# Windowed attention scores in one round of 64x32 tiles instead of a 64-wide and a 32-wide round

## The chip, the core and the metric

The kernel runs on one core of a Trainium2 chip. The core has five engines with queues of their own: TensorE (PE, matrix products; its weight loads are listed as PEld), VectorE (DVE), ScalarE (ACT), GpSimd (POOL) and SyncE (SP, which issues transfers here). The metric is the device time of one execution, in microseconds.

## The reference

The input has 16 blocks of 128 tokens by 128 features. A gated cross attention comes first; after it six layers, each with a windowed self attention and a gated MLP. The change touches the scores of the windowed attention alone. There are 16 heads of 64 features and windows of 32 tokens; the 32 queries of a window see the keys of their own window and of the one before it, so 64 keys:

```python
bq = q.reshape(b, h, nw, w, d)
bk2, bv2 = (look(bk), look(bv))        # the window before and the own one: 64 keys
mask = (it < jb) | (it > jb + w) | (jb == -1)
sim = jnp.einsum('bhwie,bhwje->bhwij', bq, bk2) * QK_SCALE
sim = jnp.where(mask, -jnp.finfo(sim.dtype).max, sim)
attn = jax.nn.softmax(sim, -1)
out = jnp.einsum('bhwij,bhwje->bhwie', attn, bv2)
```

The first window has no keys before it; there the mask covers what the 64 slots hold too much.

## The kernel before, in words

The stack of layers works on one block of 128 tokens after another: 16 blocks by 6 layers are 96 turns. A body of the main loop, `body(q)`, holds two turns in a fixed order written out by hand for each engine, with pieces of up to seven turns at once: `on(q, -1)` is a piece of turn 2q-1, `on(q, 0)` of turn 2q, and so on. So a body has two score phases, `scores(q, -1)` and `scores(q, 0)`. Between the engines semaphores count what is filled, read and copied.

For one turn PE makes q, k and v (`product`, `product_v`, line 1450) into two PSUM banks taken by turns; ACT squares q and k (line 700), DVE multiplies them with the rotary tables (lines 1074 and 1076) and POOL adds the two products (lines 509 and 516). Each bank is free for its next use when both ACT and DVE have read it. PE turns q and k around (line 1431), ACT copies them to qT and kT (line 711), and then come the scores.

`scores` (line 1471) first writes the mask into two banks with one matmul each (line 1475; the bank `bank_s[0]` is for the even heads, `bank_s[1]` for the odd ones). Then it adds the products, 64 columns for each head of a bank. A pair of heads lies in partitions 0 to 63 (s=0) and 64 to 127 (s=1) of qT and kT. SEGMENTS (line 1469) cuts the 128 queries into a piece of 64 and two of 32: the first two windows can share their 64 keys, 0 to 63. The first round does the piece of 64 for all eight pairs of heads, as tiles of 64 rows by 64 columns of the array; the second round does the two pieces of 32, as tiles of 64 by 32. Each f32 matmul of the program shows as two records of matmul and two of weight load in the trace.

Behind the scores DVE takes the row maxima (line 1094) and negates them (1102), ACT takes the exponentials (727), DVE divides by the sums (1114, 1116), PE turns the result around (1431), DVE copies it (pT, line 1109), and `attend` (lines 1499 and 1507) multiplies with v into the one bank `bank_o`, which ACT copies out (line 744) before the next `attend` may start. `project` (1520) follows.

The MLP of an earlier pair of turns is spread between: `mlp_in` (1546), the gelu on ACT (767), three gates on DVE (1159), `mlp_out` (1559). The two banks of q, k and v also take two thirds of the MLP's first product, so a gate must have read such a bank before the next `product` goes into it.

PE's order around the first phase of a body is: a third of `mlp_in`, turn probs, `scores(q, -1)`, a third of `mlp_in`, turn x, the last third, `attend`, products q and k. Around the second phase: `product` k, turn probs, turn x, `scores(q, 0)`, `attend`, `project`, `product` q.

Of the kernel before, what the change touches and what calls it, by code (L numbers as in the profile page):

```python
# [23 lines left out]
P = 128  # L24
MASKED = -1e30
LN_EPS = 1e-5
WINDOW = 32


def gated_stack(nc, x_in, ctx_in, mask_in, g_x, g_f, w_src, b_src, w_tgt, b_tgt, w_out, b_out,  # L30
# [8 lines left out]
    G = INNER // 512  # L39
    PG = HG // 2  # L40
# [8 lines left out]
    SLOTS = 2 * WINDOW  # L49
# [5 lines left out]
    with ExitStack() as ctx:  # L55
        def sb(name, shape, dt=F32):
            return ctx.enter_context(nc.sbuf_tensor(name, shape, dt))
# [82 lines left out]
        qT = sb("qT", [P, G, PG, P])  # L140
        kT = sb("kT", [P, G, PG, P])
# [23 lines left out]
        bank_s, bank_a, bank_t, bank_o, bank_c = bank[0:2], bank[2:4], bank[4:6], bank[6], bank[7]  # L165
# [1092 lines left out]
        def _(pe):  # L1258
# [20 lines left out]
            for i, w in enumerate((wo_n[:, :], wu_n[:, 0, :], wu_n[:, 1, :])):  # L1279
                ins = pe.transpose(bank_m[0][:, P * i:P * (i + 1)], w, ident[:, :])  # L1280
# [3 lines left out]
            for n, at_row, size in [(NB, ROW["mask"], T), (L, ROW["lng"], D), (L, ROW["lnb"], D)] + \  # L1284
                    [(L, ROW["b1"] + FI * i + P * c, FS[c]) for i in range(2) for c in range(FC)]:
                ins = pe.transpose(bank_m[1][0:size, at_col:at_col + n], rows[0:n, at_row:at_row + size], ident[0:n, 0:n])
# [147 lines left out]
            def all_copied(names, q, d):  # L1434
                for b, n in TR.latest(names, q, d):
                    pe.wait_ge(T_copied[b], TR.after(n, q, d))
# [32 lines left out]
            SEGMENTS = [(slice(0, 64), slice(0, 64)), (slice(64, 96), slice(32, 96)), (slice(96, 128), slice(64, 128))]  # L1469

            def scores(q, d):
                all_copied(["q0", "q1", "k0", "k1"], q, d)
                pe.wait_ge(s_smask, 1)
                for s in range(2):
                    pe.matmul(bank_s[s][:, :], ident_b[:, :], smask[:, :], start=True, stop=False, skip_group_check=True)  # L1475
                for segments in (SEGMENTS[:1], SEGMENTS[1:]):
                    for g in range(G):
                        for p in range(PG):
                            c = SLOTS * (PG * g + p)
                            for queries, keys in segments:  # L1480
                                for s in range(2):
                                    r = slice(64 * s, 64 * s + 64)
                                    ins = pe.matmul(bank_s[s][queries, c:c + SLOTS], qT[r, g, p, queries], kT[r, g, p, keys],  # L1483
                                                    start=False, stop=(g == G - 1 and p == PG - 1), skip_group_check=True)
                ins.then_inc(S_filled, 1)

            def turn_probs(q, d, g):
# [75 lines left out]
            def body(q):  # L1563
# [4 lines left out]
                if on(q, -1):  # L1568
                    scores(q, -1)
# [46 lines left out]
                if on(q, 0):  # L1616
                    scores(q, 0)
# [81 lines left out]
```

## Time and profile before

| | before |
|---|---|
| median of three runs | 2023.2 us (2023.15 to 2024.15) |
| the profiled execution's own time | 2023.0 us |
| its span, first to last instruction | 2021.2 us |
| PE busy | 1915.5 us, 95% |
| DVE, ACT, POOL busy | 78%, 76%, 72% |
| chain of work that ended last | PE 64%, DVE 17%, issue 15% |
| mean granted TensorE clock | 0.979 |

Times in the rows are microseconds from the start of the span. In the main loop the granted clock is 1.00 throughout. A busy PE is not a PE at its peak: overlapping matmuls count once, and a record lasts longer than the step to the next. An operation that waits for something shows idle time before it, with the engine and line that released it behind an arrow.

### The profile page before, as it was taken

To read this page: it belongs to the slowest core of one execution; us is meant where nothing else is said; L and a number is where in the kernel's file an instruction comes from. 1 tells how busy PE (TensorE), PEld (TensorE's weight loads), DVE (VectorE), ACT (ScalarE), POOL (GpSimd) and SP (SyncE) were. 2 spreads that over 40 slices of the span, in tenths; PEclk is the share of its full clock that TensorE was granted. 3 is DMA by queue.
4 is the path that set the end of the run, shared out by engine and by line. 5 is a ranking of instruction groups with operands and counts; after the bars stand their busy time and mean duration, and the time that the engine had idled before them with its cause. 6 is when DMAs were issued, how large, how long until landed. Compare 5 with 4: busy or idle time off the path is not lost.

```text
span 2021.2 us, 71901 instructions
## 1 busy us (share of the span) xinstructions
PE 1915.5 (95%) x26260; PEld 1433.6 (71%) x26260; DVE 1573.1 (78%) x3205; ACT 1538.4 (76%) x5067; POOL 1449.7 (72%) x1094
## 2 busy tenths in 40 slices
PE   4886999999999999999999999999999999999996
PEld 3663777777777777777777777777777777777775
DVE  3885778878878878878778778778878778788883
ACT  2544788888788888878878878878878878878874
POOL 1004877878878778778778778778778778778781
PEclk9887999999999999999999999999999999999998
DMA  5000110112111011111011111011111011111011
GB/s 156 12 0 11 33 31 24 31 31 62 42 31 27 25 39 54 42 31 31 21 42 52 42 31 31 21 42 52 42 31 31 21 48 45 42 31 31 21 34 32
DMA packets 53457, 73.53 MB, mean 36 GB/s; under 512 B 9216, under 2 KB 22682, under 8 KB 53280
## 3 DMA queue, kind: packets, MB, share of 16 engines
q1 hardware_dynamic: 52236, 71.66, 12.9%
q10 hardware_dynamic: 1172, 1.21, 0.2%
q8 instruction: 31, 0.51, 0.1%
q14 instruction: 18, 0.15, 0.0%
HBM read 21.46 MB, written 1.05 MB: 11 GB/s over the span
## 4 chain that ended last, share of the span: by engine, by line
PE 64%; DVE 17%; issue 15%; ACT 2%; POOL 1%; DVEq 0%; ACTq 0%; POOLq 0%
PE bank L1450 15%; PE bank L1507 14%; PE bank L1431 10%; PE bank L1483 10%; PE bank L1546 6%; PE bank L1520 6%; DVE rope_u L1076 4%; DVE ss L1085 3%; DVE xn L1150 2%; PE bank L1475 2%; DVE rope_t L1074 2%; DVE probs L1116 2%; ACT sq L700 1%; DVE st L1135 1%; DVE pT L1109 1%
## 5 line engine op out<-in xcount | busy, mean ns | idle before, releaser
L727 ACT ACTIVATE probs<-bank,nb,rs 128x64 f32<-128x64 f32 x1536 | 604.6, 437 | 4.7 <-DVE nb L1102 4.1
L1450 PE MATMUL bank<-wqkv,xsT 128*128 128x512 f32 x1152 | 587.4, 612 | 19.3 <-ACT sq L700 13.2
L509 POOL TENSOR_TENSOR qr<-rope_t,rope_u 128x512 f32<-128x512 f32 x192 | 249.8, 1301 | 217.7 <-ACT sq L700 217.7
L1074 DVE TENSOR_TENSOR rope_t<-bank,tabs 128x512 f32<-128x512 f32 x384 | 263.0, 685 | 163.4 <-PE bank L1450 162.7
L727 ACT ACTIVATION_READ_ACCUMULATOR probs<-bank,nb,rs 128x1 f32 x1536 | 367.3, 239 | 0.0
L521 POOL TENSOR_TENSOR rs<-ss,neghalf 128x8 f32<-128x8 f32 x192 | 315.7, 1644 | 56.5 <-DVE ss L1088 51.0
L516 POOL TENSOR_TENSOR k<-rope_t,rope_u 128x512 f32<-128x512 f32 x192 | 280.8, 1463 | 65.1 <-ACT sq L700 65.1
L533 POOL TENSOR_TENSOR rs<-ss,neghalf 128x8 f32<-128x8 f32 x192 | 314.9, 1640 | 0.0
L700 ACT ACTIVATE sq<-bank 128x512 f32<-128x512 f32 x384 | 231.5, 604 | 101.5 <-DVE rope_u L1076 94.4
L1507 PE MATMUL bank<-pT,xp 64*64 64x64 f32 (+1 forms) x3072 | 306.5, 227 | 0.0
L1507 PE MATMUL bank<-pT,xpT 64*64 64x32 f32 (+1 forms) x6144 | 303.8, 217 | 0.0
L1507 PEld LDWEIGHTS bank<-pT,xpT 64*64 64x64 f32 x6144 | 282.5, 135 | 0.0
L1520 PEld LDWEIGHTS bank<-wo,oT 128*128 128x128 f32 x1536 | 211.9, 192 | 94.5 <-issue 70.5
L1450 PEld LDWEIGHTS bank<-wqkv,xsT 128*128 128x128 f32 x1152 | 186.2, 192 | 114.2 <-issue 73.9
L1507 PEld LDWEIGHTS bank<-pT,xp 64*64 64x64 f32 x3072 | 249.0, 135 | 18.9 <-issue 10.6
L1076 DVE TENSOR_TENSOR rope_u<-bank,tabs 128x512 f32<-128x512 f32 x384 | 260.5, 678 | 0.0
L1085 DVE TENSOR_REDUCE ss<-sq 128x16 f32<-128x1024 f32 x192 | 233.1, 1214 | 14.9 <-ACT sq L700 2.2
L1520 PE MATMUL bank<-wo,oT 128*128 128x128 f32 x1536 | 231.8, 279 | 0.6 <-issue 0.6
L527 POOL TENSOR_TENSOR kr<-k,rs 128x512 f32<-128x512 f32 x192 | 200.1, 1042 | 29.4 <-POOL rs L521 27.8
L1483 PEld LDWEIGHTS bank<-kT,qT 64*32 64x32 f32 (+1 forms) x9216 | 186.9, 116 | 47.2 <-issue 40.8
L1116 DVE TENSOR_TENSOR probs<-probs,prec 128x512 f32<-128x512 f32 x192 | 206.8, 1077 | 6.6
L1483 PE MATMUL bank<-kT,qT 64*32 64x64 f32 (+1 forms) x9216 | 208.9, 219 | 0.0
(151 smaller groups left out, 3187.1 us busy)
## 6 DMA issues: line engine op xcount, KB each, us to landing
xpT<-xp SPq DMA_DIRECT2D x384, 128.0 KB, 2.4
wqkv<-in_L_ffn_Wqkv SPq DMA_DIRECT2D x36, 256.0 KB, 2.9
wo<-in_L_ffn_Wo SPq DMA_DIRECT2D x6, 512.0 KB, 3.6
ctx_g<-in_ctx SPq DMA_DIRECT2D x4, 512.0 KB, 3.9
w<-in_L_ffn_W SPq DMA_DIRECT2D x6, 341.0 KB, 2.9
mask_r<-in_mask_BxS_fk ACTq DMA_DIRECT2D x1, 1024.0 KB
out<-x SPq DMA_DIRECT2D x4, 256.0 KB, 2.8
w<-in_L_ffn_W SPq DMA_DIRECT2D x6, 128.0 KB
```

What stands on the lines that cost most here:

```text
L516: pool.tensor_tensor(k0[:, :], tc_[:, 1, :], uc[:, 1, :], ALU.add).then_inc(summed, 1)
L521: pool.tensor_tensor(rs[:, par, g, 1, :], ss[:, g, 1, :], neghalf[:, :], ALU.pow).then_inc(k_norm, 1)
L533: pool.tensor_tensor(rs[:, par, g, 0, :], ss[:, g, 0, :], neghalf[:, :], ALU.pow).then_inc(q_norm, 1)
L700: act.activation(sq[:, w, :], bank_a[b][:, :], ACT.Square).then_inc(A_read[b], 1)
L727: ins = act.activation(probs[:, g, p, s, :], bank_s[s][:, c:c + SLOTS], ACT.Exp, bias=nb[:, g, p, s:s + 1], scale=rs[:, par, g, 0, h:h + 1 ...
L1074: dve.tensor_tensor(tc_[:, w, :].rearrange("p (h d) -> p h d", d=HD), src.rearrange("p (h d) -> p h d", d=HD), tabs[:, 2 * w, ds(layer, 1) ...
L1076: dve.tensor_tensor(uc[:, w, :].rearrange("p (h s d) -> p h s d", s=2, d=HD // 2), src.rearrange("p (h s d) -> p h s d", s=2, d=HD // 2)[: ...
L1085: dve.tensor_reduce(ss0[:, :, :], sq[:, :, :].rearrange("p w (h d) -> p w h d", d=HD), AX_X, ALU.add).then_inc(ss_sum, 1)
L1450: pe.matmul(bank_a[b][:, :], xsT[:, d % 2, :], rhs, start=True, stop=True).then_inc(A_filled[b], 1)
L1483: ins = pe.matmul(bank_s[s][queries, c:c + SLOTS], qT[r, g, p, queries], kT[r, g, p, keys], start=False, stop=(g == G - 1 and p == PG - 1) ...
L1507: ins = pe.matmul(bank_o[r, P * p + queries.start:P * p + queries.stop], rows[s][i][:, c:c + HD], pT[r, g, p, queries], start=True, stop=True)
L1520: ins = pe.matmul(bank_c[:, D * i:D * (i + 1)], oT[:, i, c, :], wo[:, c, :], start=(c == 0), stop=(c == n - 1))
```

## The change

The two rounds become one. The 128 queries are cut into four windows of 32, each with its 64 keys (the first window takes keys 0 to 63, as the second does), and for each pair of heads the four windows and two heads stand next to each other in the program: eight tiles of 64 by 32, which together cover the array. The mask, the sums and the layout of the result stay the same. The number of matmuls in the program grows from 48 to 64 in each phase.

```diff
-                for segments in (SEGMENTS[:1], SEGMENTS[1:]):
-                    for g in range(G):
-                        for p in range(PG):
-                            c = SLOTS * (PG * g + p)
-                            for queries, keys in segments:
-                                for s in range(2):
-                                    r = slice(64 * s, 64 * s + 64)
-                                    ins = pe.matmul(bank_s[s][queries, c:c + SLOTS], qT[r, g, p, queries], kT[r, g, p, keys],
-                                                    start=False, stop=(g == G - 1 and p == PG - 1), skip_group_check=True)
+                for g in range(G):
+                    for p in range(PG):
+                        c = SLOTS * (PG * g + p)
+                        for i in range(P // WINDOW):
+                            queries, first = slice(WINDOW * i, WINDOW * i + WINDOW), WINDOW * max(i - 1, 0)
+                            for s in range(2):
+                                r = slice(64 * s, 64 * s + 64)
+                                ins = pe.matmul(bank_s[s][queries, c:c + SLOTS], qT[r, g, p, queries], kT[r, g, p, first:first + SLOTS],
+                                                start=False, stop=(g == G - 1 and p == PG - 1), skip_group_check=True)
```

On PE, around the second phase of the loop's body, the program of before reads as follows (line, operation, result and operands, size; `probs` and `xc` are the transposes ahead, `smask` the mask, L1495 and L1499 the start of `attend`):

```order
L1431 MATMUL bank<-ident,probs 128x128 x4
L1439 REGISTER_ALU
L1431 MATMUL bank<-ident,xc 128x128
L1475 MATMUL bank<-smask,ident_b 128x512 x2
L1483 MATMUL bank<-kT,qT 64x64 x16
L1483 MATMUL bank<-kT,qT 32x64 x32
L1495 REGISTER_ALU
L1499 MATMUL bank<-ident_b 128x1
```

and the changed program in the same place:

```order
L1431 MATMUL bank<-ident,probs 128x128 x4
L1439 REGISTER_ALU
L1431 MATMUL bank<-ident,xc 128x128
L1475 MATMUL bank<-smask,ident_b 128x512 x2
L1483 MATMUL bank<-kT,qT 32x64 x64
L1495 REGISTER_ALU
L1499 MATMUL bank<-ident_b 128x1
```

Sixteen matmuls of one form and thirty-two of another became sixty-four of one; nothing else moved on PE, and the other engines' programs are the same.

## Rows read from the trace of the kernel before

**Rows 1.** The page: PE's busy time, and the chain that ended last by engine.

```profile
PE 1915.5 (95%) x26260; PEld 1433.6 (71%) x26260; DVE 1573.1 (78%) x3205; ACT 1538.4 (76%) x5067; POOL 1449.7 (72%) x1094
...
PE 64%; DVE 17%; issue 15%; ACT 2%; POOL 1%; DVEq 0%; ACTq 0%; POOLq 0%
```

**Rows 2.** Groups by line and form: tile, moving shape, count; busy us, mean ns.

```profile
L1483 PE MATMUL bank<-kT,qT 64*64 64x64 f32 x3072 | 110.2, 221 | 0.0
L1483 PE MATMUL bank<-kT,qT 64*32 64x64 f32 x6144 | 105.4, 218 | 0.0
L1483 PEld LDWEIGHTS bank<-kT,qT 64*64 64x64 f32 x3072 | 97.0, 134 | 40.8 <-issue 40.8
L1483 PEld LDWEIGHTS bank<-kT,qT 64*32 64x32 f32 x6144 | 89.9, 107 | 6.5
L1475 PE MATMUL bank<-smask,ident_b 128*128 128x512 bf16 x192 | 57.2, 380 | 0.3 <-ACT kT L711 0.3
```

**Rows 3.** Line 1483 by stretches of one phase: its two rounds.

```profile
core 0: us, PE busy (x) PEld busy (x), PEclk, DMA share, GB/s
1018.82:1019.90 1.08, 1.08 (x33) 1.01 (x33) 1.00 0.68 192
1019.90:1020.92 1.02, 1.02 (x68) 0.93 (x64) 1.00 0.00 0
```

**Rows 4.** PE's timeline over one body: start, duration, line, operation, idle before.

```profile
1037.10 2.18 PE L1483 MATMUL bank<-kT,qT 64*64 64x64 f32 x96
...
1042.76 1.98 PE L1450 MATMUL bank<-wqkv,xsT 128*128 128x512 f32 x4
...
1056.51 2.18 PE L1483 MATMUL bank<-kT,qT 64*64 64x64 f32 x96
1058.62 0.18 PE L1499 MATMUL bank<-ident_b 128*128 128x1 bf16 x1
...
1070.55 0.44 PE L1431 MATMUL bank<-ident,xn 128*128 128x128 f32 x2 [0.22 <-DVE pT L1109]
...
1074.76 2.17 PE L1483 MATMUL bank<-kT,qT 64*64 64x64 f32 x96
```

**Rows 5.** PE's timeline in the cross attention, line 1357; columns as in rows 4.

```profile
67.40 0.65 PE L1357 MATMUL bank<-xpT,xv 128*32 128x128 f32 x16
```

**Rows 6.** DVE's timeline in the same body.

```profile
1039.13 0.59 DVE L1088 TENSOR_SCALAR ss<-ss 128x16 f32<-128x16 f32 x1
1039.64 1.27 DVE L1094 TENSOR_REDUCE mx<-bank 128x8 f32<-128x512 f32 x2
...
1041.32 0.48 DVE L1159 SCALAR_TENSOR_TENSOR uT<-bank,b1c,uT 128x256 f32<-128x256 f32 x1
...
1053.05 0.69 DVE L1116 TENSOR_TENSOR probs<-probs,prec 128x512 f32<-128x512 f32 x1
...
1056.36 0.68 DVE L1076 TENSOR_TENSOR rope_u<-bank,tabs 128x512 f32<-128x512 f32 x1
...
1060.51 0.18 DVE L1102 SCALAR_TENSOR_TENSOR nb<-mx,rs 128x16 f32<-128x16 f32 x1
...
1065.01 1.45 DVE L1116 TENSOR_TENSOR probs<-probs,prec 128x512 f32<-128x512 f32 x1
...
1069.82 0.68 DVE L1109 COPY pT<-bank 128x512 f32<-128x512 f32 x1
```

**Rows 7.** POOL's timeline in the same body.

```profile
1038.38 1.31 POOL L516 TENSOR_TENSOR k<-rope_t,rope_u 128x512 f32<-128x512 f32 x1
...
1064.62 1.29 POOL L509 TENSOR_TENSOR qr<-rope_t,rope_u 128x512 f32<-128x512 f32 x1 [0.89 <-ACT sq L700]
```

**Rows 8.** ACT's timeline in the same body.

```profile
1057.08 0.60 ACT L700 ACTIVATE sq<-bank 128x512 f32<-128x512 f32 x1 [1.21 <-DVE rope_u L1076]
1057.57 0.59 ACT L744 ACTIVATE oT<-bank 128x512 f32<-128x512 f32 x1
...
1060.85 0.40 ACT L727 ACTIVATE probs<-bank,nb,rs 128x64 f32<-128x64 f32 x1
...
1063.90 1.26 ACT L700 ACTIVATE sq<-bank 128x512 f32<-128x512 f32 x2
```

## The prediction

> **What bounds the kernel now.** I read the page first: PE is busy 95% of the span, the other three engines 72 to 78%, and the chain of work that ended last lies on PE for 64% and on DVE for 17% [rows 1]. Then the groups by line, which show the two forms that the scores have today [rows 2], the stretches of one score phase [rows 3], and one body of the main loop on PE from the timeline [rows 4]. A body holds two score phases, starting at 1037.10 and 1056.51, and the next body's first is at 1074.76: 37.66 us a body. Each phase starts 96 matmul records (two for each f32 matmul of the program) and holds PE for about 2.10 us, and nothing overlaps it on PE. PE stalls in a body almost nowhere; the visible one is 0.22 us ahead of the transposes of xn, behind the copy of pT on DVE [rows 4]. So the phases are on the path, but what runs beside them on DVE, ACT and POOL decides how much of a shorter phase comes back. That is the question of this change.
>
> **The phase itself.** The 64-wide round takes 1.08 us for 32 records, two abreast: 16 steps of 67 ns. The 32-wide round takes 1.02 us for 64 records, four abreast: 16 steps of 64 ns [rows 3]. The step does not depend on how many tiles stand abreast, two or four, since each tile streams the same 64 columns. The change drops the 64-wide round (1.08 us with the turn from one tile form to the other in it) and widens the other to 16 steps with eight abreast. At the same step that is 1.02 us; I add 0.03 us for four more starts at the ends and take 1.05 us for the phase, 1.05 us less than now. The two mask matmuls ahead (L1475) stay. The bounds of this step, eight abreast being nowhere in the trace: from below, every start at the pace of the 64-wide round, 1.08/32 = 34 ns, so 128 x 34 = 4.3 us, 2.2 us a phase lost. From above, 1.05 us gained. That all four column strips of the array can stream side by side at all is shown by the cross attention: 16 records of 128x32 tiles over 128 columns in 0.65 us from the first start to the last end [rows 5], 41 ns each, where one after another, at twice the step of 64 columns, they would take over 2 us. So I take the upper end, by the step that stayed the same from two to four abreast.
>
> The Trainium skill ("TensorE: Matmul & The Clock Gate", section "Wait — 56ns, not 53.3ns?") says that starts of consecutive matmuls never come closer than about 25 ns, however small they are. By that rule 128 starts would take 3.2 us, an estimate, and the change would be slower by about 1.1 us a phase. This trace disagrees already: 64 starts in 1.02 us are 16 ns apart [rows 3], so the rule cannot hold across tiles, but it stays in the slower rival.
>
> **What the first phase gives back (1037.10).** Everything behind it on PE could move up by 1.05 us until something else is late. The next product (the four records at 1042.76) writes the bank from which the first gate of the MLP reads. Three gates run on DVE from 1041.32; the first takes 0.48 us and ends at 1041.80 [rows 6]. From the end of a DVE operation to the PE instruction it releases it is 0.05 us (pT ends at 1069.82 + 0.68 = 1070.50, the xn transposes start at 1070.55 [rows 4, 6]); so the product cannot start before about 1041.86, and the cap is 1042.76 - 1041.86 = 0.90 us. The gates don't move with the phase: they stand behind the row maxima (1039.64) and these behind the small ss operation, which took 0.59 us and ended at 1039.72, just as POOL's sum k ended (1038.38 + 1.31 = 1039.69) [rows 6, 7]. The maxima need the scores too, but these end at 1037.10 + 2.18 = 1039.28, before that. The gelu that the first gate needs follows the MLP matmuls and moves with PE. So 0.90 of 1.05 us; the cover is 0.15 us, and a phase that gains less than 0.90 gives all of it back. Behind the product, DVE had been idle for its result, ACT and POOL wait on DVE and PE, so all of them move by 0.90.
>
> **What the second phase gives back (1056.51).** Behind it comes attend, whose first instruction (L1499, 1058.62) waits for the single output bank to be copied out by ACT. That copy (1057.57 + 0.59) ends at 1058.16; it follows the square at 1057.08, which waits for rope_u at 1056.36 [rows 6, 8], and that for a product ahead of the phase. So attend moves by 1058.62 - 1058.22 = 0.40 us at most. Nor does this arrive: the chain goes on over DVE. There the scaling of probs at 1065.01 takes 1.45 us, against 0.69 us at 1053.05: it ends 0.55 us after POOL's sum qr (1064.62 + 1.29 = 1065.91), as if it had only begun with POOL done [rows 6, 7]. That sum waits for the square at 1063.90 on ACT, behind eight exponentials from 1060.85 [rows 8], and these wait for the negated maxima, which end at 1060.51 + 0.18 = 1060.69 [rows 6] and rest on the same square at 1057.08, not on the phase. The exponentials can therefore move by about 1060.85 - 1060.75 = 0.10 us, POOL and the scaling behind them too, then pT and the xn transposes at 1070.55. The second phase gives 0.10 us.
>
> **The sum.** 0.90 + 0.10 = 1.00 us a body. 192 mask matmuls, two a phase, are 96 phases [rows 2]; 48 pairs x 1.00 = 48 us, the few bodies of the ramps counted like the others. The profiled execution took 2023.0 us for its span of 2021.2; 2023.0 - 48 = 1975. The median of the runs is 2023.2, 0.2 above the profiled one, so I leave it at 1975.
>
> **The rivals.**
> (1) The scaling on DVE comes first. If attend moves by 0.40, the scaling stands ready at 1065.01 - 0.40 = 1064.61 (in the old times) and POOL's sum at 1064.62 - 0.10 = 1064.52. 0.09 us decide. If DVE is first, 0.40 stays: 1.30 us a body, 62 us, 1961. Against it: POOL is ahead by my reading.
> (2) Nothing else is late: 2 x 1.05 x 48 = 101 us, 1922. For it speaks only that PE leads the chain; three rows above speak against.
> (3) Strips take turns at loading weights. A load of 64 columns lasts 134 ns, of 32 columns 107 [rows 2], so 32 columns cost 27 ns; four strips of one row half in turn are 108 ns, which fits into the steps seen so far (two strips a half, 54 of 64 ns). Then the phase is 16 x 0.108 + 0.12 for its ends = 1.85 us, 0.25 gained; 0.25 + 0.10 a body, 17 us, 2006.
> (4) The starts are already at their limit: 128 at 16 ns are 2.04 us, and nothing changes, 2023 or 6 us below it.
> (5) Slower: PE's own front puts out starts more slowly when each goes to another of eight tiles. It sits in all 96 phases, on PE, which leads the chain, so it counts in full; it turns the sign above 2.10/128 = 16.4 ns a start. Midway between the two paces of the trace (16 and 34 ns) 128 starts are 3.2 us, 1.1 us more than now, 106 us in all: 2129. For it: the 64-wide round's 34 ns. Against it: that pace is set by two tiles that are both occupied, not by the front.
>
> **How the numbers follow.** Forecast 0.52, (1) 0.15, (2) 0.04, (3) 0.13, (4) 0.08, (5) 0.08. A difference of 0.2%, 4 us, is about what a measurement of this kernel can tell from none. Faster is the forecast with (1), (2) and (3), 0.84; same is (4), 0.08; slower is (5), 0.08. The range leaves out (2), (4) and (5), 0.20: from 1955, a little below (1), to 2012, a little above (3). The forecast's own range is 1966 to 1985, 0.2 us a body to either side.
>
> **What would show it.** In the profile after: one form of scores, 128 records a phase in about 1.05 us (3 and 5 would show 1.85 or over 2.1). A body of 36.7 us instead of 37.66. PE idle ahead of the product behind the first gate, released by DVE uT; PE idle ahead of L1499 for some 0.6 us, released by ACT oT, and 0.5 instead of 0.22 us ahead of the xn transposes; the scaling of probs in the second half still 1.4 us long, ending about 0.55 us behind POOL's qr. A body of 36.3 with that scaling at 0.7 us would be (1). The prediction is wrong if the phase does not come out near 1.05 us, or if the row maxima or the negated maxima turn out to have waited for the scores: then the caps of 0.90 and 0.10 are too low.

## The result, and the profile after

The changed kernel takes 2004.2 us (median of four runs, 2003.8 to 2009.7); the kernel before took 2023.7 us beside it (four runs, 2023.2 to 2025.3). The ratio is 0.991 (95% interval 0.989 to 0.993). That is 19.5 us faster where 48 were forecast: the sign is right, and the size is two fifths of it.

First the page of the kernel after: busy time of each engine, the chain that ended last by engine, and the groups of line 1483.

```profile
PE 1866.8 (93%) x29236; PEld 1376.9 (69%) x29332; DVE 1554.0 (77%) x3205; ACT 1534.0 (76%) x5067; POOL 1452.7 (72%) x1094
...
PE 58%; DVE 19%; issue 18%; ACT 3%; POOL 1%; DVEq 1%; ACTq 0%; POOLq 0%
...
L1483 PE MATMUL bank<-kT,qT 64*32 64x64 f32 x12288 | 143.0, 225 | 2.0 <-issue 2.0
L1483 PEld LDWEIGHTS bank<-kT,qT 64*32 64x32 f32 x12288 | 127.1, 105 | 42.6 <-issue 42.6
```

Against [rows 1] PE is busy for 49 us less, and in the chain its share falls while DVE, ACT and "issue" grow: part of the time given back on PE has become waits. The two forms of [rows 2] are one: 12,288 records, 128 in each of 96 phases. The mean of a record is as it was (225 against 218 to 221 ns); a record's length says nothing of the step to the next.

The next rows are PE's timeline over one body of the kernel after (start, duration, line, operation, idle before), and answer to [rows 4].

```profile
1034.47 1.48 PE L1483 MATMUL bank<-kT,qT 64*32 64x64 f32 x128
1035.88 1.13 PE L1546 MATMUL bank<-xnT,w 128*128 128x256 f32 x4
...
1039.44 1.98 PE L1450 MATMUL bank<-wqkv,xsT 128*128 128x512 f32 x4
...
1053.18 1.48 PE L1483 MATMUL bank<-kT,qT 64*32 64x64 f32 x128
1054.97 0.17 PE L1499 MATMUL bank<-ident_b 128*128 128x1 bf16 x1 [0.30 <-ACT oT L744]
...
1067.13 0.44 PE L1431 MATMUL bank<-ident,xn 128*128 128x128 f32 x2 [0.40 <-DVE pT L1109]
1067.40 0.17 PE L1499 MATMUL bank<-ident_b 128*128 128x1 bf16 x1
...
1069.09 0.65 PE L1431 MATMUL bank<-ident,kr 128*128 128x128 f32 x4
1069.83 1.09 PE L1546 MATMUL bank<-xnT,w 128*85 128x256 f32 x4
...
1071.72 0.29 PE L1483 MATMUL bank<-kT,qT 64*32 64x64 f32 x8
```

The body is 1071.72 - 1034.47 = 37.25 us, 0.41 less than before; 48 x 0.41 = 19.7 us, close to the 19.5 us by which the medians differ. Cut at the same instructions as [rows 4], it divides so:

| stretch on PE | before | after | gained |
|---|---|---|---|
| first scores to product (L1450) | 5.66 | 4.97 | 0.69 |
| product to second scores | 13.75 | 13.74 | 0.01 |
| second scores to transposes of xn | 14.04 | 13.95 | 0.09 |
| transposes of xn to next scores | 4.21 | 4.59 | -0.38 |
| body | 37.66 | 37.25 | 0.41 |

Three things are to be read from it. A phase takes 1.41 us (from its first start to the next instruction, 1035.88 - 1034.47) where 1.05 was forecast. Of the first phase's 0.69 us all comes back, of the second's 0.09. And a stretch that the prediction never looked at, from the transposes of xn to the body's end, lost 0.38 us.

**Inside the phase.** Weight loads of line 1483 on PE, from the timelines of two stretches of that first phase, then of the whole phase with the load of the next stage:

```profile
1034.46 0.38 PEld L1483 LDWEIGHTS bank<-kT,qT 64*32 64x32 f32 x34 [0.42 <-issue]
...
1034.74 1.05 PEld L1483 LDWEIGHTS bank<-kT,qT 64*32 64x32 f32 x95
...
1034.46 1.32 PEld L1483 LDWEIGHTS bank<-kT,qT 64*32 64x32 f32 x128 [0.42 <-issue]
1035.88 0.19 PEld L1546 LDWEIGHTS bank<-xnT,w 128*128 128x128 f32 x1
```

The same whole phase in the kernel before, the one at 1037.10 of [rows 4]:

```profile
1037.10 2.01 PEld L1483 LDWEIGHTS bank<-kT,qT 64*64 64x64 f32 x96 [0.42 <-issue]
1039.20 0.19 PEld L1546 LDWEIGHTS bank<-xnT,w 128*128 128x128 f32 x1
```

The loads end at 1034.46 + 1.32 = 1035.78 and one lasts about 0.10 us, so all 128 start within 1.22 us. From the last start to the next stage it is 0.20 us more. This end belongs to the old phase too: its last load starts at about 1037.10 + 2.01 - 0.11 = 1039.00, 0.20 us before 1039.20.

The starts of the single records in the trace divide the 1.22 us further. The first 33 loads start within 0.20 us, 6 ns apart. Then come two pauses, of 79 and 56 ns, and later two of 34 and 33 ns, 0.20 us together. Outside these pauses the loads behind the first 33 start 9.0 ns apart, 0.82 us in all. In the old second round four loads stand 54 ns from the next four.

**At the body's end.** Here DVE scales the probabilities (L1116) while POOL works out kr (L527). First the kernel before, then the kernel after, from the timelines of DVE and POOL:

```profile
1070.72 0.20 DVE L1114 RECIPROCAL prec<-probs_sum 128x8 f32<-128x8 f32 x1 [0.23 <-ACT probs L727]
1070.96 1.46 DVE L1116 TENSOR_TENSOR probs<-probs,prec 128x512 f32<-128x512 f32 x1
...
1070.83 1.04 POOL L527 TENSOR_TENSOR kr<-k,rs 128x512 f32<-128x512 f32 x1 [0.16 <-POOL rs L521]
```

```profile
1067.12 0.20 DVE L1114 RECIPROCAL prec<-probs_sum 128x8 f32<-128x8 f32 x1
1067.36 0.69 DVE L1116 TENSOR_TENSOR probs<-probs,prec 128x512 f32<-128x512 f32 x1
...
1067.40 1.56 POOL L527 TENSOR_TENSOR kr<-k,rs 128x512 f32<-128x512 f32 x1 [0.16 <-POOL rs L521]
```

Before, kr starts 0.13 us ahead of the scaling, and the scaling takes 1.46 us instead of 0.69; nobody on PE is late for it. After, the scaling starts 0.04 us ahead, takes 0.69, and kr takes 1.56 us instead of 1.04. It is done at 1068.96, and the transposes of kr on PE follow at 1069.09, 1.69 us behind L1499 of `attend` where it was 1.61; from there to L1546 it is 0.74 us (before 0.50) and from L1546 to the transposes of probs 0.93 (before 0.86).

### The profile page after: what moved, and what is told of

It reads as the page before. It is cut to its first block, busy times and chain, and to the rows that moved or that the text cites. A ratio compares the mean times of both kernels' runs of the same rounds, so it can differ in the third digit from the quotient of the medians.

```text
span 2007.9 us, 77949 instructions
## 1 busy us (share of the span) xinstructions
PE 1866.8 (93%) x29236; PEld 1376.9 (69%) x29332; DVE 1554.0 (77%) x3205; ACT 1534.0 (76%) x5067; POOL 1452.7 (72%) x1094
## 3 DMA queue, kind: packets, MB, share of 16 engines
HBM read 21.46 MB, written 1.05 MB: 11 GB/s over the span
## 4 chain that ended last, share of the span: by engine, by line
PE 58%; DVE 19%; issue 18%; ACT 3%; POOL 1%; DVEq 1%; ACTq 0%; POOLq 0%
PE bank L1450 16%; PE bank L1507 14%; PE bank L1431 10%; PE bank L1546 7%; PE bank L1520 6%; DVE rope_u L1076 5%; PE bank L1483 3%; DVE ss L1085 3%; DVE xn L1150 2%; DVE rope_t L1074 2%; ACT sq L700 2%; DVE probs L1116 1%; ACT oT L744 1%; DVE st L1135 1%; DVE pT L1109 1%
## 5 line engine op out<-in xcount | busy, mean ns | idle before, releaser
L1450 PE MATMUL bank<-wqkv,xsT 128*128 128x512 f32 x1152 | 589.5, 614 | 21.7 <-ACT sq L700 13.1
L727 ACT ACTIVATION_READ_ACCUMULATOR probs<-bank,nb,rs 128x1 f32 x1536 | 382.2, 249 | 0.0
L1074 DVE TENSOR_TENSOR rope_t<-bank,tabs 128x512 f32<-128x512 f32 x384 | 263.7, 687 | 135.8 <-PE bank L1450 135.0
L1507 PE MATMUL bank<-pT,xp 64*64 64x32 f32 (+1 forms) x3072 | 306.8, 228 | 0.0
L700 ACT ACTIVATE sq<-bank 128x512 f32<-128x512 f32 x384 | 221.5, 609 | 97.6 <-DVE rope_u L1076 97.4
L1450 PEld LDWEIGHTS bank<-wqkv,xsT 128*128 128x128 f32 x1152 | 187.0, 192 | 116.5 <-issue 74.9
L527 POOL TENSOR_TENSOR kr<-k,rs 128x512 f32<-128x512 f32 x192 | 221.7, 1155 | 29.4 <-POOL rs L521 27.8
L1116 DVE TENSOR_TENSOR probs<-probs,prec 128x512 f32<-128x512 f32 x192 | 179.7, 936 | 6.6
L711 ACT ACTIVATE kT<-bank 128x512 f32<-128x512 f32 x192 | 118.3, 616 | 85.3 <-PE bank L1431 85.3
L744 ACT ACTIVATE oT<-bank 128x512 f32<-128x512 f32 x192 | 116.3, 606 | 76.3 <-PE bank L1507 76.3
```

The lines of the kernel that those rows point to most:

```text
L700: act.activation(sq[:, w, :], bank_a[b][:, :], ACT.Square).then_inc(A_read[b], 1)
L727: ins = act.activation(probs[:, g, p, s, :], bank_s[s][:, c:c + SLOTS], ACT.Exp, bias=nb[:, g, p, s:s + 1], scale=rs[:, par, g, 0, h:h + 1 ...
L1074: dve.tensor_tensor(tc_[:, w, :].rearrange("p (h d) -> p h d", d=HD), src.rearrange("p (h d) -> p h d", d=HD), tabs[:, 2 * w, ds(layer, 1) ...
L1450: pe.matmul(bank_a[b][:, :], xsT[:, d % 2, :], rhs, start=True, stop=True).then_inc(A_filled[b], 1)
L1507: ins = pe.matmul(bank_o[r, P * p + queries.start:P * p + queries.stop], rows[s][i][:, c:c + HD], pT[r, g, p, queries], start=True, stop=True)
```

## The experiments

Theory R, formed from these rows: the phases give 0.69 and 0.09 us, and the loss of 0.38 comes from the change of order between the scaling and kr. Theory F: the phase is 1.41 us because PE's front hands out score matmuls no faster once what stood ready is used up, however few columns each streams. The rivals stand with each run.

**One phase alone (two kernels).** The new round in one of a body's two phases, the two old rounds in the other; `d % 2 == 1` is the first phase. The second kernel has `d % 2 == 0`.

```diff
-                for segments in (SEGMENTS[:1], SEGMENTS[1:]):
+                if d % 2 == 1:
...
+                else:
+                    for segments in (SEGMENTS[:1], SEGMENTS[1:]):
```

> The eight-abreast round only in the first phase of a body (the scores of turn 2q-1); the second phase keeps its two rounds. In the changed kernel the first phase is 0.69 us shorter, and my reading is that all of it comes back, while the second phase gives 0.1 us and, at the end of the body, flips the order of POOL's kr and DVE's scaling of probs, which costs 0.38 us. Theory R (the flip): with the second phase as before nothing flips, the body is 37.66 - 0.69 = 36.97 us and the time about 2023 - 33 = 1990 us, faster than the changed kernel. Theory L (the longer program of the loop costs at its back edge, whatever the order on POOL and DVE): about half the loss stays, body 37.16, about 1999 us. Theory P (the first phase gives only a part): 2004 us or more.

> The eight-abreast round only in the second phase of a body. Theory R: the phase is 0.69 us shorter, attend moves up by 0.3 us, the xn transposes by 0.1 us; if the flip at the end of the body comes with it, 0.38 us are lost, so the body is 37.66 - 0.10 + 0.38 = 37.94 us and the time about 2036 us, slower than before; without the flip 37.56 us and about 2018 us. Theory L: 37.75 us, about 2027 us. If the second phase gave its 0.69 us back: about 1990 us.

The first phase alone: 1990.7 us (1988.8 to 1995.9), ratio 0.983 (0.981 to 0.986). PE's timeline (line 1494 holds the old rounds, 1484 the new one):

```profile
1005.55 2.18 PE L1494 MATMUL bank<-kT,qT 64*64 64x64 f32 x96
...
1019.62 0.44 PE L1431 MATMUL bank<-ident,xn 128*128 128x128 f32 x2 [0.25 <-DVE pT L1109]
...
1023.83 1.48 PE L1484 MATMUL bank<-kT,qT 64*32 64x64 f32 x128
...
1042.55 1.67 PE L1494 MATMUL bank<-kT,qT 64*64 64x64 f32 x59
```

The body is 1042.55 - 1005.55 = 37.00 us, 0.66 less than before, and the end from xn to the scores is 1023.83 - 1019.62 = 4.21, as before: half of the change is worth more than all of it. The second phase alone: 2036.7 us (2034.5 to 2041.2), ratio 1.005 (1.003 to 1.007), slower than before, with a body of 37.96 us and 4.59 us from xn to the scores (1046.36 to 1050.95). R told both within 0.03 us a body; that the second phase is where the loss comes from is shown.

**Kr ahead of the scaling.** The changed kernel, with one pair of steps on DVE exchanged at the body's end, so that the scaling comes 1.2 us later and POOL's kr always starts first.

```diff
-                if on(q, 0):
-                    normalise(q, 0, 1)
...
+                if on(q, 0):
+                    normalise(q, 0, 1)
```

> The changed kernel with one exchange on DVE at the end of the body: the two rotary products of the next q come ahead of the scaling of probs, not behind it, so that POOL's kr starts first. Theory R: kr takes 1.04 us again instead of 1.56, the turn of k behind it is handed out in time, PE's jump back is hidden under attend, and the body is 37.25 - 0.38 = 36.87 us, about 1986 us. Theory L: the loss at the jump back stays, body 37.25 us and 2004 us.

1988.6 us (1986.7 to 1992.6), ratio 0.982 (0.980 to 0.984); the body is 1006.28 to 1043.17, 36.89 us. POOL's timeline of this kernel, at the body's end:

```profile
1020.51 1.04 POOL L527 TENSOR_TENSOR kr<-k,rs 128x512 f32<-128x512 f32 x1 [0.16 <-POOL rs L521]
```

Kr is back to 1.04 us, the stretch behind xn to 4.21 (1020.24 to 1024.45), and the 0.38 us are returned. An order that nothing in the change touches was worth 0.9% of the time (ratio 0.982 against 0.991).

**Half the columns.** To see what the phase's 1.41 us are made of: every score matmul of the changed kernel streams 32 key columns instead of 64, which leaves out half of the scores.

```diff
-  pe.matmul(bank_s[s][queries, c:c + SLOTS], qT[r, g, p, queries], kT[r, g, p, first:first + SLOTS],
+  pe.matmul(bank_s[s][queries, c:c + WINDOW], qT[r, g, p, queries], kT[r, g, p, first:first + WINDOW],
```

> The changed kernel with 32 key columns in each score matmul instead of 64 (half of the scores are left out, the mask stands in their place). The records of a phase stay 128, the streaming of each tile is halved. Theory F (the front of PE hands out one f32 matmul, two loads and two products, every 17 ns once what stood ready is used up): the phase keeps its length, 1.3 to 1.4 us. Theory C (eight tiles side by side slow each other at the operands or at the banks): the phase shrinks with the columns, to 0.7 to 0.8 us.

PE's timeline:

```profile
1009.39 1.29 PE L1483 MATMUL bank<-kT,qT 64*32 64x32 f32 x128
```

The group of 128 records takes 1.29 us against 1.48, about 1.22 from its first start to the next instruction. Half the streaming takes away 0.19 of 1.41 us, so the streaming of columns is not what sets most of the phase; C falls. (This kernel took 1995.5 us in one run; it does less work than the others, so its time says little.) By the single records the pace behind the first 33 loads hardly changes, 8.6 ns instead of 9.0. What shrinks is the rest: the first 33 take 0.13 us instead of 0.20, the pauses 0.14 instead of 0.20, the end 0.15 instead of 0.20. At 1.22 us the phase is a little below the band of F: some 0.2 us do hang on the columns. The starts can be limited by how fast PE's front gives out instructions, or by the weight loads, which this run leaves as they were. That the first 33 of the changed kernel start 6 ns apart speaks for a supply that runs dry rather than for a limit of the loads; this was not tested apart, and what makes the pauses is not shown either.

**The copy of oT first (three kernels).** The wait of 0.30 us ahead of L1499 is for ACT's copy of oT, which follows a square that itself waits for rope_u. The edit lets the copy go ahead, in three kernels: on the kernel with kr first, on the kernel before, and on the changed kernel.

```diff
-                if on(q, 1):
-                    square(q, 1, 0, 1)
                 if on(q, -1):
                     copy_o(q, -1, 0)
+                if on(q, 1):
+                    square(q, 1, 0, 1)
```

> On top of kr first: on ACT the copy of attend's output bank (oT) stands ahead of the second square, so that attend behind the second score phase no longer waits for it. My chain says that this wait is not what holds the body: PE's 0.30 us of idle time ahead of L1499 goes, but the exponentials, the square, POOL's qr and the scaling of probs behind it stay where they are, and the idle time comes back ahead of the xn transposes (0.40 becomes 0.70). Body 36.89 us as in kr first, about 1988 us. The rival, that attend's wait is what holds the second phase back: 0.3 us a body less, about 1974 us.

With kr first: 1962.9 us (1960.3 to 1965.3), ratio 0.970 (0.968 to 0.971). A body is 1013.31 to 1049.57, 36.26 us, 0.63 less than without the edit, where my reading of the chain had given nothing. PE, ACT, DVE and POOL of this kernel behind the second phase, from their timelines:

```profile
1032.02 1.48 PE L1483 MATMUL bank<-kT,qT 64*32 64x64 f32 x128
1033.43 0.18 PE L1499 MATMUL bank<-ident_b 128*128 128x1 bf16 x1
...
1036.23 0.40 ACT L727 ACTIVATE probs<-bank,nb,rs 128x64 f32<-128x64 f32 x1 [0.45 <-DVE nb L1102]
...
1036.76 0.69 DVE L1074 TENSOR_TENSOR rope_t<-bank,tabs 128x512 f32<-128x512 f32 x1 [0.22 <-PE bank L1450]
...
1039.83 0.69 DVE L1116 TENSOR_TENSOR probs<-probs,prec 128x512 f32<-128x512 f32 x1
...
1040.00 1.69 POOL L509 TENSOR_TENSOR qr<-rope_t,rope_u 128x512 f32<-128x512 f32 x1 [0.75 <-ACT sq L700]
...
1043.60 1.98 PE L1450 MATMUL bank<-wqkv,xsT 128*128 128x512 f32 x4 [0.56 <-ACT xp L706]
1045.42 0.38 PE L1431 MATMUL bank<-ident,xn 128*128 128x128 f32 x2
```

The exponentials start 4.21 us behind the scores (before 4.34) and wait for the negated maxima, qr 7.98 (before 8.11): that part of the chain moved by the small amount that I had read, 0.13 us. But the scaling, 8.50 us behind the scores before, now stands at 7.81, 0.17 us ahead of qr. It follows DVE's rotary products, and the first of these (L1074) waits for PE's product behind `attend`: 0.22 us here, longer in the kernels below. So DVE is not held up: the scaling takes 0.69 us, POOL's sum is the one that stretches (1.69), and xn comes 13.40 us behind the scores instead of 14.04. What bounds here next is ACT's copy of xp, 0.56 us ahead of the product at 1043.60.

For comparison the kernel after, DVE and POOL in the same place (its second phase starts at 1053.18), and last the same wait of L1074 in the kernel before:

```profile
1058.29 0.69 DVE L1074 TENSOR_TENSOR rope_t<-bank,tabs 128x512 f32<-128x512 f32 x1 [0.59 <-PE bank L1450]
...
1061.36 1.65 DVE L1116 TENSOR_TENSOR probs<-probs,prec 128x512 f32<-128x512 f32 x1
...
1061.16 1.30 POOL L509 TENSOR_TENSOR qr<-rope_t,rope_u 128x512 f32<-128x512 f32 x1 [0.75 <-ACT sq L700]
...
1061.94 0.69 DVE L1074 TENSOR_TENSOR rope_t<-bank,tabs 128x512 f32<-128x512 f32 x1 [0.92 <-PE bank L1450]
```

In the kernel after, POOL is ahead by 0.20 us, and the scaling ends 0.55 us behind qr, as in [rows 6, 7]. The scaling stands there 8.18 us behind the scores: the earlier `attend` had already moved it by 0.32 us, and the edit moves it by the 0.37 that turn the order over.

> The kernel before, with the one edit on ACT: the copy of oT stands ahead of the square that it followed; scores as before. Theory A (the early copy is worth something only because the shorter phase lets the output product arrive before it): before, L1499 follows the scores without a wait, so the copy is in time anyway, and the square still starts when rope_u releases it; a body of 37.66 us, 2023 us within 4. Rival B (the edit is a gain by itself, for instance through the later order of DVE and POOL, whatever the scores do): 0.3 us a body or more, 2009 us or less, and the scaling of probs behind the second phase at 0.69 us instead of 1.45.

On the kernel before the edit is worth nothing that counts: 2023.4 us (2022.1 to 2024.6) beside 2025.7 (2022.7 to 2028.5), ratio 0.999 (0.998 to 1.000), a body of 37.69 us (999.33 to 1037.02) and a scaling of 1.45 us. Theory A holds: the copy was in time there.

> The changed kernel with the same edit on ACT alone, and DVE's order at the end of the body left as it was (the scaling of probs ahead of the rope products). Theory R (the loss at the body's end comes only where the scaling starts ahead of POOL's kr): with the copy early, xn and with it kr come 0.55 us earlier against the exponentials, so that POOL's kr starts first again, at 1.04 us; from xn to the next scores 4.2 us, a body of 36.3, 1966 us. Rival D (the loss belongs to the order on DVE whichever comes first): from xn to the next scores 4.6 us, a body of 36.64, 1981 us, kr at 1.5 us.

On the changed kernel alone, DVE's order as it was: 1958.0 us (1957.6 to 1962.9), ratio 0.967 (0.965 to 0.969), the fastest of all. Rows of PE, DVE and POOL over one body:

```profile
1009.97 1.49 PE L1483 MATMUL bank<-kT,qT 64*32 64x64 f32 x128
...
1028.69 1.48 PE L1483 MATMUL bank<-kT,qT 64*32 64x64 f32 x128
1030.11 0.18 PE L1499 MATMUL bank<-ident_b 128*128 128x1 bf16 x1
...
1036.50 0.69 DVE L1116 TENSOR_TENSOR probs<-probs,prec 128x512 f32<-128x512 f32 x1
...
1036.67 1.69 POOL L509 TENSOR_TENSOR qr<-rope_t,rope_u 128x512 f32<-128x512 f32 x1 [0.76 <-ACT sq L700]
...
1042.07 0.38 PE L1431 MATMUL bank<-ident,xn 128*128 128x128 f32 x2
...
1046.23 1.49 PE L1483 MATMUL bank<-kT,qT 64*32 64x64 f32 x128
...
1042.05 1.04 POOL L527 TENSOR_TENSOR kr<-k,rs 128x512 f32<-128x512 f32 x1 [0.16 <-POOL rs L521]
...
1042.87 0.77 DVE L1116 TENSOR_TENSOR probs<-probs,prec 128x512 f32<-128x512 f32 x1
```

The body is 36.26 us. Kr starts 0.82 us ahead of the scaling and takes 1.04, and from xn to the scores it is 4.16 us: R holds, D falls. In the middle the scaling starts ahead of qr, by the same 0.17 us as with kr first. Against before the gain is 0.69 us from first to second scores (19.41 to 18.72), 0.69 from the second scores to L1499 (2.11 to 1.42), and nothing elsewhere (11.93 to 11.96, 4.21 to 4.16): each phase now returns all that it was shortened by. The edit on ACT is worth nothing on the old scores and 46 us on the new ones.

**The square early (three kernels).** By the same chain, POOL's sum qr could be freed sooner if ACT did the square that it waits for between the two halves of the exponentials. Tried on the kernel with kr first, on that with oT first as well, and on the kernel before.

```diff
-                if on(q, 0):
-                    softmax_exp(q, 0, 0, 1)
                 if on(q, 1):
                     square(q, 1, 1, 0)
+                if on(q, 0):
+                    softmax_exp(q, 0, 0, 1)
```

> On top of kr first: on ACT the square of q (second half of the heads, turn 2q+1) stands between the first four and the last four exponentials of turn 2q, not behind all eight. My chain: POOL's qr starts about 1.4 us earlier and is done before DVE scales probs, the scaling takes 0.7 us instead of 1.65, and PE's 0.40 us of idle time ahead of the xn transposes goes; body 36.89 - 0.40 = 36.49 us, about 1969 us. The rival (the scaling is slow for another reason than POOL's sum, or DVE is late anyway): body 36.89, 1988 us.

> Both edits on top of kr first. If the two waits of the second phase are in a row, attend for oT and xn behind the exponentials and qr, only both together give the whole phase back: 0.30 + 0.40 us, body 36.19 us, about 1955 us. If each stands alone: not below the better of the two, about 1969 us.

> The kernel before with the early square alone, to tell what of the gain belongs to that edit and not to the scores. PE is idle there for 0.22 us ahead of the xn transposes and no more, so at most that much: body 37.66 - 0.22 = 37.44 us, some 10 us faster than before. If it gave 0.4 us or more a body, the gain of the early square would have nothing to do with the shorter phase.

Measured: 1992.5 us (1990.2 to 1993.6; ratio 0.984, 0.983 to 0.986), 1978.7 (1976.8 to 1981.6; 0.978, 0.976 to 0.980) and 2038.3 (2035.2 to 2041.0; 1.008, 1.006 to 1.009). All three are slower than the same kernel without the edit, by 4, 16 and 15 us, where I had expected gains of 8 to 19, or no gain. The 4 us alone would be within the spread of the runs; the body is 37.01 us (1006.90 to 1043.91) against 36.89. ACT, DVE and PE of the first of them, from their timelines:

```profile
1013.40 0.60 ACT L700 ACTIVATE sq<-bank 128x512 f32<-128x512 f32 x1 [0.64 <-DVE rope_u L1076]
...
1018.39 1.15 ACT L706 ACTIVATE xp<-bank 128x512 f32<-128x512 f32 x2
...
1015.82 0.69 DVE L1116 TENSOR_TENSOR probs<-probs,prec 128x512 f32<-128x512 f32 x1
...
1019.23 1.98 PE L1450 MATMUL bank<-wqkv,xsT 128*128 128x512 f32 x4 [0.94 <-ACT xp L706]
```

The scaling is at 0.69 us, as wished. But the square stands on ACT for 0.64 us until DVE's rope_u lets it go, with four exponentials and the copies of xp queued behind it, and PE's product then waits 0.94 us for xp (in the kernel with kr first alone, 0.19). The other two show the same 0.94. I had priced what the square released and not what it would wait for.

## Why the prediction was right or wrong

- **The phase itself** was mis-sized: 1.05 us were taken, 1.41 measured. The step that failed is "At the same step that is 1.02 us". The old round of 1.02 us, cut into 16 steps of 64 ns, had the 0.20 us at the end of the phase in it; four abreast really step by 54 ns. Eight abreast do not keep this step: without the pauses and the end their starts take 0.20 + 0.82 = 1.02 us, which is the forecast's figure by luck. The pauses, 0.20 us, and the end, 0.20, stand on top of it; the 1.05 had only 0.03 for the ends. Counted over the whole phase a start takes 11 ns, between the forecast, 8.2 ns, and (4), 16 ns. Rivals (3), 1.85 us, and (5), over 2.1, are out; that the time, 2004, lies beside the 2006 of (3) is chance. The rule of the Trainium skill in "TensorE: Matmul & The Clock Gate" (section "Wait — 56ns, not 53.3ns?"), starts never closer than about 25 ns, is contradicted once more: 128 starts in 1.41 us are 11 ns apart.
- **The first phase** gives 0.69 instead of 0.90 us, all that there was; the cap at the MLP's gate, 0.90, was never reached, and the product at 1039.44 starts without a wait. No run tests whether the cap is where I put it.
- **The second phase** was sized right by its own chain: 0.10 forecast, 0.09 measured. L1499 waits for the copy of oT, as named, xn comes 0.40 us late behind pT, and the scaling takes 1.65 us and ends 0.55 us behind qr. The runs with oT first show why it held: POOL was ahead of DVE by 0.20 us. Where attend moves further, that order turns over, and all 0.69 us come through. How much of this the order alone carries is read from the rows: no run has the early copy and the new scores with POOL still first. This is the mechanism of rival (1), at the place and with the kind of margin that it named.
- **What was left out** is the body's end. I followed each phase up to the transposes of xn and took the rest to move along. There the scaling overtook kr, by 0.04 us, for -0.38. In the old rows the scaling's start hung on 0.23 us of waiting for the exponentials, and that wait is gone. Counted from the second scores, kr moved by 0.10 us (14.32 to 14.22) and the scaling by 0.27 (14.45 to 14.18). That the loss hangs on this order is shown by the kernel with kr first, and by the last one, where kr came first by itself. How the later kr costs 0.38 us can be read from a record that the timelines leave out, the jump back of PE's loop (COMPARE_BRANCH at L1659, 0.21 us). In the kernels before and after, with one phase alone, with kr first and in the old kernel with oT first, it starts 0.24 us behind the end of kr, in the median of 43 bodies each. Before, that is 1.56 us behind the first transpose of xn, still under `attend` and 0.33 us ahead of the transposes of kr. After, it is 2.08 us, 0.11 us behind the first of them, and the first weight load of L1546 starts only 0.63 us behind the jump. The second phase alone, which lost too, has the jump at 2.07 us; the first phase alone and kr first, which did not lose, have it at 1.56. So PE's jump waits for kr, and a later kr brings it out from under `attend`. No run moves the jump by itself.
- **The sum**: 0.90 + 0.10 = 1.00 was forecast; 0.69 + 0.10 - 0.38 = 0.41 came. With the phase at its true length alone I would have said 0.79, 38 us, 1985; the kernel with kr first, where the loss is removed, measured 1988.6.

One figure needs a caution: the profiled execution of the kernel after took 2009.7 us, 5 more than its other three. The difference is not in the body. The rows of the granted clock, in 40 slices of 50 us, read for the kernel after and for the one with oT first alone:

```profile
PEclk9787999999999999999999999999999999999998
```

```profile
PEclk9887999999999999999999999999999999999998
```

The second slice is lower (7 against 8): between 50 and 100 us the mean granted clock was 0.74 in the kernel after and 0.82 in the kernel before, whose row reads like the second of these. The first scores start at 196.5 us against 192.2, so 4.3 us of the 5 are lost ahead of the main loop.

## What to carry to other kernels

When a stage becomes shorter, follow the work through the whole loop body to the same instruction of the next one, and list each place where two engines stand within a few tenths of a microsecond of each other: which of them starts first can be worth more than what the shorter stage gives back (here 0.38 us lost against 0.09 gained). A cap on what a change gives back (here the copy of oT) is an edit to try with it; the same exchange of two lines on ACT was worth nothing before the change and 46 us behind it. Before moving an instruction forward to release somebody, read what it waits for itself, and who is queued behind it.

## What the runs showed of the hardware

- Weight loads of score matmuls on eight tiles of 64 by 32 start 6 ns apart for the first 33 and 9.0 ns apart behind them, with four pauses of 0.20 us together; from the last start to the next stage it is 0.20 us. Halving the columns that each matmul streams changes the 9.0 ns to 8.6 and shortens the 1.41 us by only 0.19.
- The scaling on DVE (L1116, two operands in SBUF, 0.69 us where it starts first) and a POOL sum or product (1.29 and 1.04 us where it starts first) hardly run side by side in these rows. The one that starts first keeps its length; the other ends 0.5 to 1.2 us behind the first, 0.12 to 0.14 us short of its own length: the scaling takes 1.45 to 1.65 us, qr 1.69, kr 1.56. A start 0.04 us earlier was enough to decide which.
- PE's jump back at the end of the loop's body starts 0.24 us behind the end of kr in six kernels, and later in the others; the first weight load of L1546 starts 0.63 to 0.72 us behind the jump (medians). In the kernel before this lies under `attend` and shows nowhere as a wait.
